# Routed attention with one compare per tile, stationary queries and two-head value blocks; filler matmuls in layernorm; table waits moved to the users

**Trace summary.** How to read it: one execution, slowest core, us unless ns; L and a number is a source line. 1 busy time by engine, 2 the same in 40 slices (tenths; PEclk the granted TensorE clock), 3 DMA queues, 4 the chain that set the end, 5 groups by cost and what they waited for, 6 DMA issues and landing times. The chain is left out here.

```text
span 1028.9 us, 14268 instructions; the slowest of 8 cores (1016.0 to 1028.9 us)
## 1 busy us (share of the span) xinstructions
PE 714.7 (69%) x4939; PEld 422.3 (41%) x4956; DVE 629.8 (61%) x1233; ACT 416.8 (41%) x817; POOL 396.7 (39%) x336
## 2 busy tenths in 40 slices
PE   4377366745879998848987797853466647876776
PEld 1012255534423332326765476621222233664555
DVE  4698513453598783167735675377899956545633
ACT  4531122312306656536643575334333313632552
POOL 3473102101201222249901883120766617804621
PEclk9599555765889999979989899978688968988987
DMA  5870000001721000011100011001554311100010
GB/s 171 243 169 22 11 0 21 10 1 44 176 90 38 2 3 2 1 60 22 38 16 12 12 33 33 1 15 44 178 169 151 115 49 22 32 12 11 20 24 11
DMA packets 18501, 53.57 MB, mean 52 GB/s; under 512 B 3983, under 2 KB 6415, under 8 KB 17263
## 3 DMA queue, kind: packets, MB, share of 16 engines
q1 hardware_dynamic: 18431, 52.66, 18.5%
HBM read 43.73 MB, written 1.64 MB: 44 GB/s over the span
## 5 line engine op out<-in xcount | busy, mean ns | idle before, releaser
L343 POOL TENSOR_TENSOR arena<-arena 128x928 f32<-128x928 f32 (+1 forms) x48 | 106.2, 2216 | 56.7 <-DVE arena L361 40.7
L361 DVE TENSOR_TENSOR_SCAN arena<-psum,arena 128x1024 f32<-128x1024 f32 x48 | 109.3, 2278 | 6.5 <-POOL arena L343 6.5
L1497 DVE TENSOR_REDUCE causal_peak_parts<-psum 128x1 f32<-128x512 f32 (+3 forms) x152 | 91.6, 653 | 16.3 <-PE psum L1325 8.8
L2225 POOL TENSOR_TENSOR arena<-arena,w_minus_half 128x16 f32<-128x16 f32 x27 | 78.6, 2910 | 47.3 <-DVE arena L2090 47.3
L1448 ACT ACTIVATE arena<-psum 128x512 f32<-128x512 f32 (+1 forms) x152 | 74.4, 598 | 42.9 <-PE psum L1356 32.9
L303 PE MATMUL psum<-arena,m_sel 96*128 96x132 bf16 (+1 forms) x96 | 27.5, 374 | 83.2 <-DVE arena L383 57.2
L316 PE MATMUL psum<-arena,weights_first 128*128 128x132 f32 (+1 forms) x192 | 83.2, 566 | 0.0
L1749 PE MATMUL psum<-weights_layers,arena 128*128 128x512 f32 x108 | 62.7, 710 | 27.6 <-DVE arena L2079 19.3
L1987 ACT ACTIVATE arena<-psum,arena 128x128 f32<-128x128 f32 x208 | 56.6, 383 | 55.4 <-DVE arena L2106 55.4
L1268 POOL TENSOR_SCALAR_AFFINE_SELECT arena<-arena 128x128 f32<-128x128 f32 (+2 forms) x88 | 30.0, 344 | 126.7 <-ACT arena L1448 123.4
L327 ACT ACTIVATE psum<-arena,weights_later 128x1024 f32<-128x1024 f32 x32 | 35.7, 1117 | 61.4 <-DVE arena L361 61.4
(11 more groups left out here) (330 smaller groups left out, 1632.4 us busy)
## 6 DMA issues: line engine op xcount, KB each, us to landing
arena<-scan_rows_large SPq DMA_DIRECT2D x32, 512.0 KB, 3.7
arena<-scan_rows_small SPq DMA_DIRECT2D x32, 256.0 KB, 4.9
arena<-arena SPq DMA_DIRECT2D x54, 130.0 KB, 2.3
arena<-in_c_pads SPq DMA_DIRECT2D x4, 896.0 KB
arena<-causal_parts SPq DMA_DIRECT2D x18, 192.0 KB
weights_layers<-in_pack_layers SPq DMA_DIRECT2D x1, 3378.0 KB, 20.1
weights_later<-in_pack_later SPq DMA_DIRECT2D x1, 1838.5 KB, 11.5
causal_parts<-arena SPq DMA_DIRECT2D x6, 192.0 KB, 6.5
```

What stands on the lines that cost most here:

```text
L343: pool.tensor_tensor(inputs[:, s % 2, 0:OWN], lane(k, s % U)[:, 0:OWN], du(o)[:, 0:OWN], ALU.mult).then_inc(input_up.sem, 1)
L361: dve.tensor_tensor_scan(state[s % U], decay(s), inputs[:, s % 2], 0.0, ALU.mult, ALU.add).then_inc(scanned.sem, 1)
L1497: dve.tensor_reduce(part[:, heads[0]:heads[0] + len(heads), qt, half:half + 1].rearrange("p h a -> p (h a)"), place[:, 0:len(heads) * size ...
L2225: pool.tensor_tensor(RN[:, s4, :], SS[:, s4, :], k.minus_half[:, 0:2 * HEADS], ALU.pow).then_inc(rn_in.sem, 1)
```

**Starting point.**

- median of 3 runs: 1029.83 us (1028.88 to 1078.88)
- profiled execution: 1030.64 us; span of its slowest core 1028.9 us, of the other cores 1016.0 to 1021.2 us
- PE, DVE, ACT, POOL busy: 69%, 61%, 41%, 39% of the span
- mean granted clock of TensorE, slowest core: 0.835
- first routed stage behind its layernorm: 111.2 to about 162.2 us: PE busy 30.0 us in the 50 us to 161.2, DVE 16.7
- second routed stage, its layernorm included: 192.9 to 250.3 us
- local stages, start of their layernorms: 438.4 and 839.0 us

**Reference program.**

```python
def _L0_ffn_ref(x, w_router, W_qkv, W_out, g1, g2, W1, W2, W3):   # H, HD, CAP = 16, 8, 64
    scores = x @ w_router
    _, idx = jax.lax.top_k(scores, CAP)
    x_sel = jnp.take_along_axis(x, idx[:, :, None], axis=1)
    h = rmsnorm(x_sel, g1)
    qkv = (h @ W_qkv.T).reshape(Bq, CAP, 3, H, HD)
    q, k, v = jnp.moveaxis(qkv, 2, 0)
    att = jnp.einsum('bqhd,bkhd->bhqk', q, k) / math.sqrt(HD)
    mask = jnp.triu(jnp.ones((CAP, CAP), bool), 1)
    att = jax.nn.softmax(jnp.where(mask, -jnp.inf, att), axis=-1)
    o = jnp.einsum('bhqk,bkhd->bqhd', att, v).reshape(Bq, CAP, Dq)
    x_attn = o @ W_out.T
    h2 = rmsnorm(x_sel + x_attn, g2)
    x_ff = jax.nn.silu(h2 @ W1.T) * (h2 @ W2.T) @ W3.T
    return x.at[jnp.arange(Bq)[:, None], idx].set(x_sel + x_attn + x_ff)
```

**Patch.** In every layernorm but the first, PE runs 12 matmuls whose results nobody reads, and the clearing of semaphores is shared out among SyncE, ACT and PE. The local stages wait for their tables on PE and DVE in the stage's own block, and no longer on SyncE in the layernorm block. In the routed stage, one compare per tile covers the earlier tiles and the diagonal (with a table of ones and a triangle as second operand), in two halves; the 16-head scores are made with the queries as the stationary operand and head-masked keys as the moving one; softmax and its transposes go in two halves; the values are laid out as blocks of two heads with zeros in between, so that one matmul serves two heads; a one-element Silu stands behind the copy of the probabilities. Cut to its core:

```diff
@@ layernorm, pe
-            for sem in k.spent[1::2]:
+            for sem in k.spent[7::8]:
                 pe.sem_clear(sem)
+            if k.identb_in:
+                k.keep_warm(pe, 12)
...
+        def keep_warm(pe, n):
+            for _ in range(n):
+                pe.matmul(k.bank[7].rearrange("p (n c) -> p n c", n=4), k.identb, k.identb.unsqueeze(1).broadcast_to([P, 4, P]), start=True, stop=True)
@@ local_transformer, pe
                 a.begin()
+                pe.wait_ge(tables.sem, tables.at(32))
@@ local_transformer, dve
                 a.clear()
+                dve.wait_ge(tables.sem, tables.at(32))
                 for tile in tiles[0]:
                     a.table(tile)
@@ local_tables
-    sp.wait_ge(loaded.sem, loaded.at(32))
@@ routed_ffn, pe
-            for j in range(TPB - 1):
-                for i in range(j + 1, TPB):
+            wait(pe, "match", TPB)
+            for j in range(TPB):
+                for i in range(j, TPB):
...
-            for n in range(PAIRS):
-                pe.matmul(bank[3][:, n * CAP:(n + 1) * CAP], QB[:, 2 * n:2 * n + 2, :].rearrange("p h q -> p (h q)"), KT,
-                          start=n == 0, stop=True, skip_group_check=True)
-            inc(pe.matmul(bank[3], k.identb, MASK, start=False, stop=True, skip_group_check=True), "s_up")
+            pe.matmul(bank[3], k.identb, MASK, start=True, stop=False, skip_group_check=True)
+            wait(pe, "q", 1)
+            for r in range(2):
+                wait(pe, "kb", r + 1)
+                mm = pe.matmul(bank[3][CAP * r:CAP * (r + 1), :], QT, KB[:, PAIRS * r:PAIRS * (r + 1), :].rearrange("p h q -> p (h q)"),
+                               start=False, stop=True, skip_group_check=True)
...
-            for n in range(PAIRS):
-                mm = pe.transpose(bank[n // 4][0:CAP, (n % 4) * P:(n % 4 + 1) * P], E[:, n, :], k.ident)
+            for half in range(2):
+                wait(pe, "exp", half + 1)
+                for m in (2 * half, 2 * half + 1):
+                    mm = pe.transpose(bank[(2, 6)[half]][:, m % 2 * P:(m % 2 + 1) * P], E[:, 2 * m:2 * m + 2, :].rearrange("p c t -> p (c t)"), k.ident)
+                inc(mm, "pt_up")
...
-            for h in range(HEADS):
-                mm = pe.matmul(bank[5][0:CAP, h * (HD + 1):(h + 1) * (HD + 1)], PT[:, h // 2, CAP * (h % 2):CAP * (h % 2 + 1)],
-                               V[:, h, :], start=True, stop=True)
+            for half in range(2):
+                wait(pe, ("pt_by_act", "pt_by_dve")[half], 1)
+                for m in (2 * half, 2 * half + 1):
+                    for r in range(2):
+                        n = 4 * r + m
+                        mm = pe.matmul(bank[5][0:CAP, 2 * n * (HD + 1):2 * (n + 1) * (HD + 1)], PT[:, m, CAP * r:CAP * (r + 1)],
+                                       VB[:, n, :, :].rearrange("p a e -> p (a e)"), start=True, stop=True)
@@ routed_ffn, act
-            inc(act.copy(PT.rearrange("p c r -> p (c r)"), psum[0:CAP, 0:2 * BANK]), "pt")
+            inc(act.copy(PT[:, 0:2, :].rearrange("p m q -> p (m q)"), bank[2][:, 0:2 * P]), "pt_by_act")
+            act.activation(SIL[0:1, 0, 0:1], XS[0:1, 0:1], ACT.Silu)
@@ routed_ffn, dve
-            for j in range(1, TPB):
-                inc(dve.tensor_scalar(MATCH[:, j, 0:j * P], SCORE[:, 0:j * P], COL[:, j:j + 1], None, ALU.is_ge, ALU.add,
-                                      accum_out=PARTS[:, j, 0:1]), "pairs")
-            for j in range(TPB):
-                col, own = COL[:, j:j + 1], SCORE[:, j * P:(j + 1) * P]
-                dve.tensor_scalar(SAME[:, 0, j, :], own, col, None, ALU.is_gt, ALU.add, accum_out=PARTS[:, j, 1:2])
-                inc(dve.scalar_tensor_tensor(out=SAME[:, 1, j, :], in0=own, scalar=col, in1=BEFORE,
-                                             op0=ALU.is_equal, op1=ALU.mult, accum_out=PARTS[:, j, 2:3]), "match")
+            for h in range(HALVES):
+                wait(dve, "col_up", h + 1)
...
+                for j in tiles_of(h):
+                    inc(dve.scalar_tensor_tensor(out=MATCH[:, j, 0:(j + 1) * P], in0=SCORE[:, 0:(j + 1) * P], scalar=COL[:, j:j + 1],
+                                                 in1=EARLIER[:, SEQ - (j + 1) * P:SEQ], op0=ALU.is_ge, op1=ALU.mult,
+                                                 accum_out=AHEAD[:, j:j + 1]), "match")
```

More of the change, by code:

```diff
@@ L161, in _ @@
                 sp.sem_clear(sem)
+            for sem in k.spent[3::8]:
+                sp.sem_clear(sem)
         @block.scalar
         def _(act):
+            for sem in k.spent[1::4]:
+                act.sem_clear(sem)
             def normal(u):
@@ L1545, in local_transformer @@
             units.append(gated_units(k, depth, attention[-1], groups[depth], own))
+        tables = k.count("local_tables")
         with nc.Block() as block:
@@ L2519, in routed_ffn @@
     XS, XA, H, O, S2, H2, Y, SQ = (place(D)[0:CAP] for _ in range(8))
-    HT, QT, KT, OT, H2T = (place(CAP) for _ in range(5))
-    V = place(HEADS, HD + 1)[0:CAP]
+    QT, OT, H2T = (place(CAP) for _ in range(3))
+    HT = place(2, CAP)
+    VB = place(PAIRS, 2, HD + 1)
     SIL, PROD = place(NC, CAP), place(NC, CAP)
-    HEADMASK, PLACES, BEFORE = place(HEADS), place(CAP), place(P)
-    COL, RANK, PARTS, LATER = place(TPB), place(TPB), place(TPB, 4), place(TPB)
+    HEADMASK, PLACES = place(HEADS), place(CAP)
+    COL, RANK, AHEAD, BOTH = place(TPB), place(TPB), place(TPB), place(TPB)
     ONE = place(1).bitcast(BF16)[:, 0:1]
@@ L2527, in routed_ffn @@
     PEAK, INV = place(PAIRS), place(HEADS)[0:CAP]
-    names = ("loaded", "resid", "routed", "score", "col_up", "col", "match", "pairs", "later_up", "shares", "rank", "hott", "hotr_up", "hotr", "picked", "xs", "ss",
-             "rs", "h", "h_up", "ht", "qk_up", "qk", "v_up", "v", "qb", "s_up", "soft", "exp", "pt_up", "pt", "pv", "inv", "o",
+    LATER = EARLIER[:, SEQ:SEQ + TPB]
+    names = ("loaded", "resid", "routed", "score", "col_up", "col", "match", "ready", "later_up", "both", "rank", "hott", "hotr_up", "hotr", "picked", "xs", "ss",
+             "rs", "h", "h_up", "ht", "qk_up", "q", "v_up", "v", "kb", "s_up", "peak", "soft", "exp", "pt_up", "pt_by_act", "pt_by_dve", "pv", "inv", "o",
              "ot_up", "ot", "xa_up", "xa", "up", "sil", "prod", "down", "y", "spread", "added")
     c = {n: k.count("route_" + n) for n in names}
+    QUAD = PAIRS // 2
     def inc(ins, name):
@@ L2537, in wait, with of, tiles_of @@
         eng.wait_ge(c[name].sem, c[name].at(n))
+    def of(h):
+        return slice(h * BANK, (h + 1) * BANK)
+    def tiles_of(h):
+        return range(h * PER_HALF, (h + 1) * PER_HALF)
     with nc.Block() as block:
@@ L2542, in _ @@
             d = k.dram
-            for into, source in ((PLACES, d["c_places"]), (BEFORE, d["c_before"]), (MASK, d["c_ranks"]), (HEADMASK, d["c_heads"])):
+            for into, source in ((EARLIER[:, SEQ - P:], d["c_before"]), (PLACES, d["c_places"]), (MASK, d["c_ranks"]), (HEADMASK, d["c_heads"])):
                 sp.dma_start(into, source).then_inc(c["loaded"].sem, 16)
@@ L2548, in _ @@
         def _(pool):
[L2549 to L2554, removed]
+            inc(pool.memset(EARLIER[:, 0:SEQ - P], 1.0), "ready")
+            inc(pool.memset(ONE, 1.0), "ready")
+            inc(pool.memset(VB, 0.0), "ready")
+            wait(pool, "ready", 3)
+            for a in range(2):
+                rows = slice(a * CAP, (a + 1) * CAP)
+                inc(pool.memset(VB[rows, :, a, HD:HD + 1], 1.0), "ready")
+            wait(pool, "ready", 5)
             inc(pool.tensor_tensor(k.xpart(0), k.xpart(0), k.zpart(0), ALU.add), "resid")
@@ L2564, in _ @@
             for h in range(HALVES):
-                inc(pe.matmul(bank[h], w["router_wide"], FT[:, h * BANK:(h + 1) * BANK], start=True, stop=True), "routed")
+                inc(pe.matmul(bank[h], w["router_wide"], FT[:, of(h)], start=True, stop=True), "routed")
             for h in range(HALVES):
                 wait(pe, "score", h + 1)
[L2568 to L2573, removed]
-            for j in range(TPB - 1):
-                for i in range(j + 1, TPB):
-                    mm = pe.matmul(bank[4][:, j:j + 1], MATCH[:, i, j * P:(j + 1) * P], ONE, start=i == j + 1, stop=i == TPB - 1)
+                for j in tiles_of(h):
+                    mm = pe.transpose(bank[(2, 6)[h]][:, j:j + 1], SCORE[0:1, j * P:(j + 1) * P], k.ident[0:1, 0:1])
+                inc(mm, "col_up")
+            wait(pe, "ready", 2)
+            wait(pe, "match", TPB)
+            for j in range(TPB):
+                for i in range(j, TPB):
+                    mm = pe.matmul(bank[4][:, j:j + 1], MATCH[:, i, j * P:(j + 1) * P], ONE, start=i == j, stop=i == TPB - 1)
             inc(mm, "later_up")
-            wait(pe, "hott", 1)
-            for j in range(TPB):
-                mm = pe.matmul(bank[3][0:CAP, 0:D], HOTT[:, j, :], k.Zpad[:, k.zindex(j), :], start=j == 0, stop=j == TPB - 1)
+            for h in range(HALVES):
```

(81 more changed lines are left out.)

30 lines of the change are left out of this document (14 added, 16 removed).

**Outcome.** The kernel now needs 3.1% less time.

The changed kernel takes 996.12 us (median of 4 runs, 993.86 to 1000.61) against 1029.36 us before; the ratio is 0.9692 with a 95% interval of 0.964 to 0.9745. The profiled execution took 997.94 us, its slowest core 996.2 us. The median of its cores is 990.6 us and was 1019.3 us; so nearly 29 us are gone from the median core, and the rest of the 33 us lies in how far the slowest core stands above the others (10 us in the profile before, 6 after), which differs from one execution to the next.

A forecast was written before the change was run, and what follows sets the result against it. The prediction took chains of short operations, with PE, DVE and ACT taking turns, to bound the kernel, so chain savings come off the end one for one: 18 + 4 + 6 = 28 us, so 1002 us, range 994 to 1013.

The forecast's parts named there:

- the two routed stages: Routed stages: a shorter chain of compares, scores, softmax and values saves about 9 us a stage, 18 us in two.
- the term for the clock: Layernorms: twelve fillers hold the clock up, halving transposes and first projections; 1 to 2 us in most stages, 6 us counted.
- The rival: Clock theory, stated for the no-fillers run: fillers give most gain; without them routed stages exceed 52 us; no chance given.
- Compares: Routed stage: eight compares take about 5.9 us, 36 one-column matmuls about 1.1 us behind them; selection starts 3.3 us earlier.
- Scores: Routed stage: two products, 3.7 us, no shorter than the old 3.65, start sooner with the mask added before; about 1.5 us.
- Softmax and value matmuls: Routed stage: half the transposes and copied columns, two pipelined halves, 2.1 us less; half the value matmuls, 1.7 to 2.2 us.
- Table waits: Local stages: the block no longer waits for tables after layernorm; gain 2.5 us, and 1.5 us in the second local stage.

**Why the prediction was right, and where its terms were off.**

The prediction was 1002 us in a range of 994 to 1013, faster with 0.84, by 18 us from the two routed stages, 4 from the moved table waits and 6 from the clock. The kernel went from 1029.36 to 996.12 us: right in its direction and inside its range, 6 us below its centre. The routed stages and the table waits gave what they were said to give and a little more; the term for the clock came out in size but mostly not by the way it was argued, and that part is luck.

**The main cause is the shorter chain of the routed stages.** They were forecast to lose 9 us each. With the fillers left out they went from 58.9 to 48.5 us each on the median core, 10.4 us, and with the old routed stage put back into the changed kernel the whole took 1017.35 us in place of 996.12: 21 of the 33 us. The rival, that fillers holding TensorE's clock up make the stage fast, accounts for 1.2 to 1.3 us of a new routed stage, the difference between 48.6 and 47.4 us in the first and 48.5 and 47.2 in the second.

**Compares: forecast 3.3 us, measured 2.7.** The forecast priced eight compares at 5.9 us from the length of the old ones. The eight, which replace 23 instructions of three kinds, took 6.2 us, from 116.36 to 122.5, in place of 9.0. The matmuls that sum the other half, which ran beside the second kind of compare, became a step of their own of 1.1 us, as forecast. The start was put a little too early: without fillers the first compare came 0.75 us earlier, not 1 us. With the fillers it came 2.0 us earlier, and there, in all 16 routed stages, it waited for the last load of the stage's constants, which the forecast had named as the limit of what the clock could give here. The compares use only the first of these four loads; what waiting for that one alone would give was not run.

**Scores: forecast 1.5 us, measured 3.0. This term was the most mis-sized in the stage.** The forecast priced the two products of 512 columns at 3.7 us, from the router matmul, which has as many moving columns but 128 stationary ones in place of 64, at a granted clock of 0.50. Two things failed in that step. The products write to the lower and the upper 64 partitions of one bank and run side by side: they took 2.0 to 2.5 us together at about that clock, and 1.58 us at 1.00. Made to run in turn, they took 3.75 us at a clock of 0.54, just as priced, and 2.17 us at 1.00. And the clock was carried over from one stretch to another: in 9 of the 16 sections (8 cores, two stages) of the changed kernel it was 1.00 during the products, where the old ones stood at 0.50 in 12 of 16 and at 1.00 in none. The old shape, sixteen pieces with 128 stationary columns each, took 3.65 us at 0.50; with it put back alone, the section from the picking of the tokens to the first row maximum took 12.1 us against 9.4 to 10.3, though everything ahead of the products was new; there the clock was 0.50 in 13 of 16 sections, so being earlier did not bring the high clock by itself, and what did was not isolated. The Trainium skill, page "TensorEngine Tiling (Array Packing)", section "Overview", says that the array can be divided into independent tiles, with up to twice the speed where a dimension is 64 or less. By that rule two products of 64 stationary columns need the time of one; the trace agrees near the low level, with 2.0 to 2.5 us for both against 3.75 us in turn, and at 1.00 both took 1.58 us against 2.17 in turn, the second beginning about 0.5 us behind the first, when its keys were masked.

**Softmax and value matmuls: forecast 2.1 and 1.7 to 2.2 us, measured 2.5 and 1.7 to 2.4.** Half the transposes, two engines to copy, two halves in a pipeline, half the value matmuls: from the row maximum to the values 2.65 us in place of 5.14, the values 1.2 to 1.9 us in place of 3.6. Behind them the stage takes 14.0 us in place of 14.2, so the Silu table loaded early, for which the forecast counted nothing, gave next to nothing: the first Silu now waits for its matmul instead.

**Table waits: forecast 4 us, measured 5 to 6 in the local stages.** With SyncE's wait put back, those lost 3.4 and 2.7 us and the whole went to 1005.61 us. The forecast read a gap of 3.3 us off the slowest core. On the median core PE's first transpose came only 1.6 us earlier, 7.0 to 5.4 us behind the start of layernorm; in the second local stage it came 1.6 us earlier too, yet the first exponential there came 2.8 us earlier (34.6 to 31.8, and 34.7 with SyncE's wait put back). The mean granted clock between the first projection and that exponential was 0.84 in place of about 0.80, so part of the rest is the clock; it was not tested apart.

**Fillers: forecast 6 us, measured 8.6 as a whole, of which about 3 us are shown to be theirs.** With them left out the kernel took 1004.70 us. They were to halve the transposes and the first projections in most of seven stages. That step failed outside the routed stages. In these the transposes went from 1.97 to 1.18 us and the router matmul from 3.75 to 1.96. In the local stages the first projection still took 3.75 us on most cores, since the clock had fallen while transposes and copies went on, and it began only 0.2 us earlier; band gained 0.4 us, causal attention nothing, and the large scan nothing that its scatter lets one see. About 5 us of the 8.6 lie far behind the fillers, as in the second local stage, where the same two projections, after an equal pause of 4.1 us and over 100 us behind the last filler, took 5.5 us in the kernel without them and 4.3 with them. With six fillers the routed stages kept at most 0.5 us of their gain and the second local stage 2.8 of its 3.0. And with all twelve in place and one more wait between the two score products of the routed stages, the second local stage took 187.9 us, as with none. So the far microseconds come and go with other shifts of the program in time, and the size of this term was met in good part by chance.

The Trainium skill, page "TensorE: Matmul & The Clock Gate", section "HAM oscillation — how this bites in real kernels", describes bursts of matmuls with pauses between, where the array falls back to half its clock in each pause and each burst starts cold. The trace agrees in part for the local stages: behind 2.76 us of fillers at 1.00 and a pause of 2 us the short burst of transposes still ran mostly at the high clock (0.66 us, mean 0.85), and only behind a further pause of 1.3 us did the projection run at 0.50.

**What to carry to other kernels.**

In a stage where engines take turns on small tiles, count steps: each step that is halved, split in two or moved beside another comes off the end at nearly full size, and the parts add up; here they gave 10.4 us of 58.9 per stage. Small matmuls whose outputs lie in different halves of the partitions are priced together and not in a row (here 1.58 us for two, 2.17 when kept apart, at the same clock), and a matmul that moves in time is priced at both levels of the clock, with the difference given to the range. And do not wait at the end of a block for data that only the next block's second step needs. A gain far behind an edit is not credited to it before another edit has failed to bring or remove it: a local stage moved by 3 us under an edit that left it and the fillers alone.

**What the runs showed of the hardware.**

- Twelve fillers of 512 columns took 5.30 us on a core whose clock was down (105.52 to 110.82 at 0.50) and 2.76 us ahead of the local stage at 1.00. At the low clock they ended behind the first normalized tiles: on four of the eight cores the first transpose of the first routed stage came 5.8 us behind the start of layernorm in place of 4.7. The raised clock paid that back: the first compare came at 11.6 to 12.0 us there and at 10.3 to 10.5 on the other four, against 12.3 without fillers.
- Two products of 64 stationary by 512 moving columns in f32, to different halves of a bank's partitions, took 1.58 us together at 1.00 and 2.0 to 2.5 near 0.50; one after the other 2.17 and (at 0.54) 3.75.
- Stages that no edit touches differ by 2 us and more from one kernel to the next (causal attention 183.9 to 188.0 us on the median core), at the same instructions, and the second local stage took 184.7 us in the changed kernel and 187.9 with one more wait in the routed stages. A small change is worth in the whole kernel what the stretches of the clock happen to make of it, and only the steps inside its own stage tell its own price.
